# Weight matmuls of two fields side by side, with q's rows in two interleaved halves

**Trace summary.** One profiled execution on the slowest core, in us unless ns is written; L12 is line 12 of the kernel. 1 busy time (PEld: TensorE's weight loads), 2 busy tenths in 40 slices (PEclk: granted clock), 3 DMA queues, 4 the chain that ended last, 5 costly groups with the idle time before them and its releaser, 6 DMA issues.

```text
span 287.4 us, 3915 instructions
## 1 busy us (share of the span) xinstructions
PE 265.1 (92%) x1182; PEld 214.3 (75%) x1182; DVE 206.6 (72%) x197; ACT 212.2 (74%) x224; POOL 224.7 (78%) x122
## 2 busy tenths in 40 slices
PE   1999999899979999899979997999979997999996
PEld 1996877688867887688857885788858885788885
DVE  0068598488676888688676868688667867698882
ACT  0524679577986799588977799579977799578771
POOL 5110887987889887997799797997799797997880
PEclk9999999799999999999999999999999999999999
DMA  7979874886458871886458672886368654850000
GB/s 142 197 168 209 199 164 96 201 186 146 94 117 197 178 164 37 198 187 153 111 117 201 146 164 65 202 197 148 82 145 201 145 129 100 198 123 0 2 0 0
DMA packets 31848, 39.58 MB, mean 138 GB/s; under 512 B 23248, under 2 KB 23392, under 8 KB 31712
## 3 DMA queue, kind: packets, MB, share of 16 engines
q1 hardware_dynamic: 29168, 38.42, 59.9%
q10 hardware_dynamic: 2448, 1.05, 1.9%
q0 software_dynamic: 224, 0.01, 0.1%
HBM read 5.91 MB, written 0.00 MB: 21 GB/s over the span
## 4 chain that ended last, share of the span: by engine, by line
POOL 36%; PE 22%; issue 22%; DVE 9%; ACT 7%; DMA 2%; DVEq 1%; POOLq 0%; ACTq 0%
POOL z_lo L268 23%; POOL z_hi L264 6%; POOL parts L251 6%; DVE z L398 6%; PE acc L600 5%; PE acc L596 4%; PE acc L597 4%; ACT sums L317 3%; PE acc L543 3%; PE acc L534 3%; ACT z_hi L323 2%; PE sums L525 2%; DMA x_all<-W 2%; DVE x_sum L388 1%; POOL parts L256 1%
## 5 line engine op out<-in xcount | busy, mean ns | idle before, releaser
L268 POOL TENSOR_TENSOR z_lo<-z,z_hi 128x1024 fp32r<-128x1024 f32 x64 | 153.6, 2408 | 33.7 <-ACT z_hi L323 31.2
L316 ACT ACTIVATE z_hi<-sums 128x1024 fp32r<-128x1024 f32 x64 | 65.7, 1027 | 51.7 <-DVE z L398 51.7
L403 DVE TENSOR_TENSOR z_lo<-sums,z_hi 128x1024 fp32r<-128x1024 f32 x64 | 78.1, 1221 | 35.8 <-ACT sums L317 34.8
L596 PE MATMUL acc<-z_hi,w_hi 128*128 128x512 f32 x256 | 102.2, 399 | 0.3 <-DVE w_lo L472 0.3
L597 PE MATMUL acc<-z_hi,w_lo 128*128 128x512 f32 x256 | 101.8, 398 | 0.0
L398 DVE TENSOR_TENSOR z<-sums,x_rep 128x1024 f32<-128x1024 f32 x64 | 78.0, 1218 | 21.8 <-PE sums L525 21.6
L600 PE MATMUL acc<-z_lo,w_hi 128*128 128x512 f32 x256 | 82.3, 403 | 11.9 <-POOL z_lo L268 11.9
L600 PEld LDWEIGHTS acc<-z_lo,w_hi 128*128 128x128 f32 x256 | 47.9, 191 | 27.2 <-POOL z_lo L268 17.3
L317 ACT ACTIVATE sums<-sums 128x1024 f32<-128x1024 f32 x64 | 65.5, 1024 | 0.0
L596 PEld LDWEIGHTS acc<-z_hi,w_hi 128*128 128x128 f32 x256 | 48.8, 191 | 11.6 <-DVE w_lo L472 0.6
L597 PEld LDWEIGHTS acc<-z_hi,w_lo 128*128 128x128 f32 x256 | 49.0, 191 | 11.1
(11 more groups left out here) (71 smaller groups left out, 111.9 us busy)
## 6 DMA issues: line engine op xcount, KB each, us to landing
x_rep<-x_all SPq DMA_DIRECT2D x128, 128.0 KB, 2.3
stack<-parts SPq DMA_DIRECT2D x128, 128.0 KB, 2.3
x_all<-x SPq DMA_DIRECT2D x8, 512.0 KB, 4.0
x_all<-W SPq DMA_DIRECT2D x1, 512.0 KB, 5.5
x_all<-W ACTq DMA_DIRECT2D x1, 512.0 KB, 9.3
x_all<-W ACTq DMA_DIRECT2D x1, 256.0 KB, 10.7
turns<-turns_in ACTq DMA_DIRECT2D x1, 256.0 KB, 10.4
rolls_f<-rolls_in SPq DMA_DIRECT2D x1, 128.0 KB, 10.5
```

The costliest lines, as they stand in the source:

```text
L268: nc.gpsimd.tensor_tensor(z_lo[:, s, t, :], z[:, s, t - AC, :], z_hi[:, s, t, :].bitcast(F32), ALU.subtract).then_inc(LO[t], 1)
L316: nc.scalar.activation(z_hi[:, s, t, :], bank, ACT.Square).then_inc(rounded, 1)
L403: nc.vector.tensor_tensor(z_lo[:, s, t, :], flat(sums[:, t, :, :]), z_hi[:, s, t, :].bitcast(F32), ALU.subtract).then_inc(LO[t], 1)
L596: nc.tensor.matmul(out(h), w_hi[:, t, :], cut, start=start, stop=False)
```

**Old kernel.**

| what | before |
|---|---|
| time, median of 3 runs | 288.26 us (288.02 to 289.39) |
| time of the profiled execution | 289.24 us |
| span of the profiled execution | 287.4 us |
| busy share of PE, PEld, DVE, ACT, POOL | 92%, 75%, 72%, 74%, 78% |
| mean granted TensorE clock | 0.994 |
| main queue q1, share of 16 engines | 59.9% |

**Computes.**

```python
def _cin_layer(W, b, xk, x0):
    return jnp.einsum('ohm,bhd,bmd->bod', W, xk, x0) + b[None, :, None]
h1 = _cin_layer(W1, b1, x0, x0)
h2 = _cin_layer(W2, b2, h1, x0)
h3 = _cin_layer(W3, b3, h2, x0)
stacked = jnp.concatenate([h1, h2, h3], axis=1)
pooled = stacked.sum(axis=2)
return pooled @ W_out + b_out
```

**Change tried.** W3 arrives as two transfers of 32 rows, one from SyncE's queue and one from ScalarE's. The matmuls for v and q take the fields m and m + 16 side by side as 128 columns of weights, 16 matmuls instead of 32 in each stage; v then comes out with its two halves in alternate partitions and two small matmuls with a 0/1 matrix part them. q comes out in 128 partitions, each half in alternate rows; ScalarE (10 of 16 rows) and VectorE (6) copy it with a 0/1 mask, so the other half's rows are zero. W1 and q no longer share a tile: each has its own sums (`sym_h`, `sym_g`), W1's made before q is there, and each turn adds up two matmuls. The low part of the first x moves from GpSimd to VectorE, the turns of the products go ahead of the first rolls, and `sum_x(0)` goes behind the weights.

```diff
+    pairs = np.repeat(unit, 2, 0)
+    of_h = np.concatenate([unit * SHARE, unit * SHARE], 1)
+    of_g = np.concatenate([pairs / SHARE, -pairs / SHARE], 1)
+    odd = row % 2 == 1
+    turns = np.concatenate([np.concatenate([of_h, np.concatenate([unit / SHARE, -unit / SHARE], 1)]), of_g, *excess,
+                            np.concatenate([pairs * ~odd, pairs * odd], 1)], 1)
+    picks = [sign * (g == quad) for quad in range(QUADS)] + [row // FIELDS == g, (row + g) % 2 == 0]
...
+        wg = setup[:, 0:WIDE * ROW]
+        wh = z[0:UNITS].rearrange("p a b c -> p (a b c)")[:, 0:WIDE * ROW]
...
+        G_ROWS = [range(0, 10), range(10, HALF)]
+        halves = picks[:, QUADS + 1, :]
+        def g_rows(bank):
+            return acc[:, 1 + bank, 0:len(G_ROWS[bank]) * (WIDE + 1)].rearrange("p (r c) -> p r c", c=WIDE + 1)
 
...
-            sp.dma_start(w3_sb, W3.rearrange("o h m -> o (h m)")).then_inc(w3_in, 16)
+            w3_dram = W3.rearrange("o h m -> o (h m)")
+            sp.dma_start(w3_sb[0:FIELDS], w3_dram[0:FIELDS]).then_inc(w3_in, 16)
...
-            x_low(0)
...
-            act.dma_start(v_w2[:, FIELDS:FIELDS + 1], W_out[UNITS:2 * UNITS, :]).then_inc(w2_col_in, 16)
+            act.dma_start(w3_sb[FIELDS:], W3.rearrange("o h m -> o (h m)")[FIELDS:]).then_inc(w3_in, 16)
+            act.dma_start(turns[:, APART, :], turns_in[:, APART * P:]).then_inc(apart_in, 16)
             act.dma_start(w2_sb, W2.rearrange("o h m -> o (h m)")).then_inc(w2_in, 16)
-            act.dma_start(rows[0:UNITS, 0:FIELDS, 0:FIELDS], W1).then_inc(w1_in, 16)
-            act.dma_start(turns[:].rearrange("p t c -> p (t c)"), turns_in).then_inc(consts_in, 16)
+            act.dma_start(v_w2[:, WIDE:WIDE + 1], W_out[UNITS:2 * UNITS, :]).then_inc(w2_col_in, 16)
+            act.dma_start(rows_h[:, 0:FIELDS, 0:FIELDS], W1).then_inc(w1_in, 16)
+            act.dma_start(turns[:, 0:APART, :], turns_in[:, 0:APART * P].rearrange("p (t c) -> p t c", c=P)).then_inc(consts_in, 16)
 
             def x_high(G):
...
+            act.wait_ge(picks_in_sb, 16)
+            act.wait_ge(g_done, 1)
+            for part in range(3):
+                nc.scalar.activation(rows_g[:, HALF * part:HALF * part + len(G_ROWS[0]), 0:WIDE], g_rows(0)[:, :, 0:WIDE],
+                                     ACT.Copy, scale=halves[:, part:part + 1]).then_inc(g_copied, 1)
+            act.wait_ge(products_turned, 1)
+            nc.scalar.activation(flat(w_hi[:, AC:, :]), acc[:, 3, AC * P:], ACT.Copy).then_inc(products_hi, 1)
+            act.wait_ge(squares_turned, 1)
+            nc.scalar.activation(flat(w_hi[:, CC:AC, :]), acc[:, 0, 0:2 * P], ACT.Copy, scale=0.5).then_inc(squares_hi, 1)
             squared(0, 0, CC, True)
...
+            nc.vector.tensor_copy(v_mixed[:], acc[:, 0, 0:HALF]).then_inc(v_out, 1)
+            dve.wait_ge(v_parted, 1)
+            nc.vector.tensor_copy(v_w2[:, 0:FIELDS], acc[0:UNITS, 3, 0:FIELDS]).then_inc(v_copied, 1)
+            nc.vector.tensor_copy(v_w2[:, FIELDS:WIDE], acc[0:UNITS, 3, 0:HALF]).then_inc(v_copied, 1)
...
+            dve.wait_ge(v_copied, 1)
+            nc.vector.tensor_copy(v_rep[:], v_w2[:, 0:FIELDS].unsqueeze(1).to_broadcast((UNITS, QUADS, FIELDS))).then_inc(v_whole, 1)
+            dve.wait_ge(x_hi_done, 1)
+            nc.vector.tensor_tensor(parts[:, 1, :].bitcast(F32R), x_cols(0), parts[:, 0, :], ALU.subtract).then_inc(x_lo_done, 1)
             dve.wait_ge(sq_done, 1)
             nc.vector.tensor_tensor(parts[:, 3, :].bitcast(F32R), parts[:, 3, :], parts[:, 2, :],
                                     ALU.subtract).then_inc(sq_lo_done, 1)
+            dve.wait_ge(rolls_in_sb, 16)
+            nc.vector.tensor_copy(rolls[:].rearrange("p t c -> p (t c)"), rolls_f[:]).then_inc(rolls_ready, 1)
             dve.wait_ge(w1_in, 16)
+            nc.vector.tensor_copy(rows_h[:, 0:FIELDS, FIELDS:WIDE], rows_h[:, 0:FIELDS, 0:HALF]).then_inc(wide_h, 1)
             dve.wait_ge(wide_h, 1)
+            nc.vector.tensor_copy(rows_h[:, FIELDS:WIDE, 0:WIDE], rows_h[:, 0:HALF, 0:WIDE]).then_inc(wide_h, 1)
+            dve.wait_ge(wide_h, 2)
+            of_products(sym_h, wh, sym_h_done)
+            of_squares(sym_h, wh, eight_h, sym_h_done)
+            dve.wait_ge(table_in, 1)
+            of_field_squares(low_h, wh, low_h_done)
+            dve.wait_ge(picks_in_sb, 16)
+            dve.wait_ge(g_done, 2)
+            late_g = G_ROWS[1]
+            nc.vector.tensor_tensor(
+                wg.rearrange("p (a r c) -> p a r c", a=3, c=ROW)[:, :, late_g.start:, 0:WIDE],
+                g_rows(1)[:, :, 0:WIDE].unsqueeze(1).to_broadcast((P, 3, len(late_g), WIDE)),
+                halves[:, 0:3].unsqueeze(2).unsqueeze(3).to_broadcast((P, 3, len(late_g), WIDE)), ALU.mult).then_inc(g_copied, 1)
+            dve.wait_ge(g_copied, 4)
+            of_products(sym_g, wg, sym_done)
+            of_squares(sym_g, wg, eight_g, sym_done)
+            of_field_squares(low_g, wg, low_done)
+            for bank in range(2):
+                some = len(G_ROWS[bank])
+                for k in range(2):
+                    nc.vector.tensor_tensor(
+                        low_g[:, k, :].rearrange("p (a r) -> p a r", a=2)[:, :, G_ROWS[bank].start:G_ROWS[bank].stop],
+                        g_rows(bank)[:, :, WIDE].unsqueeze(1).to_broadcast((P, 2, some)),
+                        halves[:, 0:2].unsqueeze(2).to_broadcast((P, 2, some)), ALU.mult).then_inc(low_done, 1)
+            dve.wait_ge(products_hi, 1)
+            nc.vector.tensor_tensor(flat(w_lo[:, AC:, :]), acc[:, 3, AC * P:], flat(w_hi[:, AC:, :]).bitcast(F32),
+                                    ALU.subtract).then_inc(products_ready, 1)
+            dve.wait_ge(low_h_done, 1)
+            product(0, 0, 0, 0, AC, True)
+            dve.wait_ge(squares_hi, 1)
+            nc.vector.scalar_tensor_tensor(flat(w_lo[:, CC:AC, :]), acc[:, 0, 0:2 * P], 0.5, flat(w_hi[:, CC:AC, :]).bitcast(F32),
+                                           ALU.mult, ALU.subtract).then_inc(squares_ready, 1)
+            nc.vector.tensor_scalar(flat(w_sq[:]), acc[:, 0, 0:2 * P], 0.5, None, ALU.mult).then_inc(sq_copied, 1)
+            product(0, 0, 0, 0, AD, True)
+            square_low(0, 0, CC)
+            dve.wait_ge(low_hi_done, 1)
+            nc.vector.tensor_tensor(low_lo[:], acc[:, 2, 0:P], low_hi[:].bitcast(F32), ALU.subtract).then_inc(low_ready, 1)
+            nc.vector.tensor_copy(beta[:], acc[:, 2, 2 * P:2 * P + 2]).then_inc(beta_ready, 1)
             sum_x(0)
...
+            def both_halves(w):
+                return w.rearrange("p (ha m) -> p m ha", m=HALF)
+            pe.wait_ge(w3_in, 32)
             pe.wait_ge(w3_col_in, 16)
-            w3_v = w3_sb.rearrange("p (h m) -> p m h", m=FIELDS)
-            w2_v = w2_sb.rearrange("p (h m) -> p m h", m=FIELDS)
-            for m in range(FIELDS):
-                mm = nc.tensor.matmul(acc[0:UNITS, 0, m:m + 1], w3_v[:, m, :], w3_col[UNITS:P, :], start=True, stop=True)
+            for m in range(HALF):
+                mm = nc.tensor.matmul(acc[:, 0, m:m + 1], both_halves(w3_sb)[:, m], w3_col[UNITS:P, :], start=True, stop=True)
             mm.then_inc(v_done, 1)
+            pe.wait_ge(apart_in, 16)
+            pe.wait_ge(v_out, 1)
+            for a in range(2):
+                mm = nc.tensor.matmul(acc[0:UNITS, 3, HALF * a:HALF * (a + 1)], turns[:, APART, UNITS * a:UNITS * (a + 1)],
+                                      v_mixed[:], start=True, stop=True)
+            mm.then_inc(v_parted, 1)
             pe.wait_ge(w2_in, 16)
             pe.wait_ge(w2_col_in, 16)
             pe.wait_ge(v_copied, 2)
-            for part in range(2):
-                for m in range(HALF * part, HALF * (part + 1)):
-                    at = (m % G_FIELDS) * (FIELDS + 1)
-                    mm = nc.tensor.matmul(acc[UNITS:P, m // G_FIELDS, at:at + FIELDS + 1], w2_v[:, m, :], v_w2[:],
+            for bank in range(2):
+                for m in G_ROWS[bank]:
+                    at = (m - G_ROWS[bank].start) * (WIDE + 1)
+                    mm = nc.tensor.matmul(acc[:, 1 + bank, at:at + WIDE + 1], both_halves(w2_sb)[:, m], v_w2[:],
                                           start=True, stop=True)
                 mm.then_inc(g_done, 1)
+            def turn(to, t):
+                of_tile = slice(QUADS * t, QUADS * (t + 1))
+                nc.tensor.matmul(to, sym_h[:, of_tile, :].rearrange("p k i -> p (k i)"), turns[0:UNITS, MIX_H, :],
+                                 start=True, stop=False)
+                return nc.tensor.matmul(to, sym_g[:, of_tile, :].rearrange("p k i -> p (k i)"), turns[:, MIX_G, :],
+                                        start=False, stop=True)
+            pe.wait_ge(consts_in, 16)
+            pe.wait_ge(sym_h_done, 6)
+            pe.wait_ge(sym_done, 2)
+            for t in (AC, AD):
+                mm = turn(acc[:, 3, t * P:(t + 1) * P], t)
+            mm.then_inc(products_turned, 1)
```

(159 more changed lines are left out.)

2 lines of the change are left out of this document (removed).

**Predicted.** Before the loop one chain was taken to bind: W3's landing, then weight loads for v and q. With 0.6 us sooner and 1.4 to 1.8 later, about 0.8 to 1.2 slower: 289.1 us, 286.7 to 291.0 in 8 cases of 10.

**After the run.** New time over old: 1.0209, so slower.

The changed kernel is slower: 294.85 us (293.22 to 295.62) against 288.5 us (288.02 to 289.39) for the kernel before, now the median of 4 runs, a ratio of 1.0209 with a 95% interval of 1.0159 to 1.0259. The profiled execution took 295.62 us with a span of 293.8 us. Ratios leave out a run that lies over 1.5% above the fastest of its kernel, so they need not equal the quotient of two medians.

The account below looks back on a forecast made before the run.

Parts of the forecast that it names:

- Weight loads are paid by columns: In v's and q's stages before the loop: 32 loads at 0.22 us, 7.0 us, saving 0.2 us in each stage.
- Parting v's two halves: Between v and q: a copy, four short matmul passes and another wait add an estimated 0.8 us.
- W3 on two queues: At the start, before v's matmuls: W3 split over two queues may land 1 us sooner than 6.25 us.
- From q to the first main matmul: Ahead of the loop: 16 passes instead of 8, at least 0.22 us each, enclosing 2.08 us of rolls; some 1.6 us more.
- the time that VectorE was to save after q: After q: VectorE makes W1's sums before q arrives, which shortens its part afterwards; no separate size given.
- The delay goes through the loop to the end: From the second chunk's first product (32.57 us before): some 1.6 us of delay after q passes through the loop.
- The strongest way to the other side: Loads cost per instruction: v's and q's stages shrink 3.6 us each, VectorE's work becomes the limit, ending near 286.3 us.

Follow-up runs that it names:

- the changed kernel's second: The changed kernel run once more with nothing edited, on the chip of the follow-ups: 298.6 us, ratio 1.0229 to the kernel before.

**Why the prediction was wrong.**

The forecast was 289.1 us, 0.8 to 1.2 us slower, with 35% for slower by over 0.5%; it measured 294.85 us, 6.4 us slower. The direction was right, the size was not.

**The main cause** is that the mixing ("turns") of W1's and q's sums was split into two accumulating matmuls that alternate between weights of 64 and of 128 rows. At each change of shape in the turns the weight loader waited 0.22 us, and a matmul of two passes took 0.72 us where it takes 0.43 us when all weights have 128 rows. From the first turn to the first main matmul 10.52 us passed, 5.41 before the change. With only W1's sums padded to 128 rows by zeros, the stretch fell to 6.48 us and the ratio to the kernel before from 1.0229 (1.0144 to 1.0313) to 1.0119 (1.0087 to 1.0150). The clearer pair: with W3 on one queue again and the rolls ahead of the turns again, the kernel stood at 1.0151 (1.0098 to 1.0204) without the padding and at 1.0020 (0.9993 to 1.0047) with it, about 3.8 us apart. The gaps alone are 2.3 us (eight matmuls of the turns, 0.29 us each); the rest came with an earlier rise of TensorE's pace, told below, which was not tried by itself.

The Trainium skill, "TensorEngine Tiling (Array Packing)", Key Properties, says that changing the tiling mode drains TensorE; its Tiling Modes list 64x128 apart from 128x128. This case's trace agrees, if weights of 64 rows count as the one mode and weights of 128 as the other: in the turns the weight loader is idle for 0.22 us ahead of a matmul of the other shape, and not when the shapes are equal. Behind a pass that streams one column only (33.67 and 34.19 us after the change) the profile shows no such idle time.

Point by point:

- *Weight loads are paid by columns, so half as many instructions of twice the width save little.* Right. 64 loads of 64 columns took 7.11 us before (0.111 each), 32 loads of 128 columns 7.01 us after (0.219 each); the two stages together became 0.19 us shorter, where 0.4 was forecast. The Trainium skill, "TensorE: Matmul & The Clock Gate", LDWEIGHTS, says that a load's time goes by its columns and not by its rows; the trace agrees for columns (0.219 to 0.111 us).
- *Parting v's two halves costs 0.8 us.* Right: 1.38 us from v to q's first matmul against 0.56.
- *W3 on two queues may land 1 us sooner.* Wrong in sign. In four profiles with two queues the first matmul started at 7.61, 8.04, 8.65 and 8.69 us; with one queue, in four, at 6.00 to 6.25. The half on SyncE's queue was there early (3.5 us after its issue), the half on ScalarE's took 6.6 us. The step had no row for a halved transfer, and did not ask what shares the engines with it: x's 512 KB were issued at 1.23 us, before ScalarE's half at 1.35, and landed 8.4 us after their issue where they took 10.8 in the kernel before. That x is what delays the half was not tried. This term was 2.8 us off (forecast -1.0, measured +1.79).
- *From q to the first main matmul some 1.6 us more: eight more passes at 0.22 us, with the rolls in between.* The step that failed most; that way grew by 5.05 us (7.47 to 12.52): 5.11 us from the first turn on, less 0.06 ahead of it. The price of a pass was taken from loads of one shape that follow one another; between shapes a pass costs 0.36 us, and the 16 passes took 5.75 us. The rolls were named as enclosed but not added: put ahead of the turns they saved 1.72 us. The turn of the low parts, split in the same way, was not counted (1.32 us against 0.56). And the time that VectorE was to save after q did not appear: from q to the first turn it took 2.00 us against 2.06, with a masked copy of q's late rows (1.07 us) in place of the work moved ahead.
- *The delay goes through the loop to the end.* Right, less about 1.2 us: in the profile of the kernel before, a stretch of the first granule ran at a lower granted clock (0.94 over 40 to 70 us), in that of the changed one it did not.
- *The strongest way to the other side, loads paid by instruction,* did not occur: half as many loads took 7.01 us, not some 3.5.

With W3 whole, padded turns and the rolls first, the change stands at 1.0020 (0.9993 to 1.0047): the wider weights gain nothing that can be measured. In that kernel's profile the first turn comes 0.57 us later than before the change (23.91 against 23.34); the second chunk's product is level (32.51 against 32.57), with TensorE at its faster pace from 26.6 us on instead of 32.8.

**What to carry to other kernels.**

Before a matmul is split into two that accumulate, look at the shapes of their weights: 64 zero partitions (a memset of 0.48 us, off the path) were worth about 3.8 us here. A pass beside one of the other shape cost 0.36 us instead of 0.22, which is 2.3 us of it; the rest came with the faster pace that set in earlier. Price passes by the row that has the same neighbours, not by the row that has the same size. The trace of the kernel before had such a row, where weights of 64 rows follow the turns' 128:

```profile
25.89 0.50 PEld L569 LDWEIGHTS acc<-cols,v_rep 64*128 64x128 f32 x2 [0.22 <-issue]
```

And a load halved over two queues is done when the slower queue is done: read the landing of both halves.

**What was not expected.**

- The padding brought more than the gaps. In the padded kernel TensorE's passes doubled their pace in the second pair of turns (starts 0.43 us apart at 26.26 us, 0.23 at 29.41); in the changed kernel only in the loop, near 40.6 us. What came before: the padded kernel had run turns and rolls without gaps, the changed one had paused at every change of shape. That the pauses are what held the pace down was not tried by itself. As an estimate, at one column a cycle, a 512-column pass every 0.43 us means 1.2 GHz and one every 0.23 us 2.2 GHz, near the clock's levels of 1.2 and 2.4 GHz. The granted clock in the profile reads 1.00 in both stretches, so this was to be seen in the spacing of the passes only. The changed kernel, before its rise and after:

```profile
40.20 0.63 PE L645 MATMUL acc<-z_hi,w_lo 128*128 128x512 f32 x1
40.63 0.46 PE L644 MATMUL acc<-z_hi,w_hi 128*128 128x512 f32 x1
...
41.62 0.39 PE L638 MATMUL acc<-stack,low_hi 128*128 128x512 f32 x1
41.85 0.39 PE L639 MATMUL acc<-stack,low_lo 128*128 128x512 f32 x1
```

- The first granule's stretch at a lower granted clock came and went between executions and moved 1.2 us, as much as some of the edits. From the second chunk's product to the second granule's subtraction of x on POOL it took 43.03 to 43.07 us in the five profiles that had 0.94 from 40 to 70 us (the kernel before, the changed kernel's second, and those with W3 whole, with the rolls first and with both) and 41.74 to 41.84 us in the three that had 1.00 (the changed kernel's first and the two padded ones). From there to the end of the span it took 213.3 to 214.2 us in the six profiles of the experiments, and 211.8 and 211.9 us in the first two. So what an edit gains ahead of the loop arrives at the end, and medians of four runs with and without that stretch hide it.
